# Attention scaled by each run's largest score in a chunk, one fused sum per tile; sort products ahead of the filters

### What is the reference?

```python
e = leaky_relu(alpha_s[src] + alpha_d[dst], 0.2)          # 4 heads
m = segment_max(e, dst)
p = exp(e - m[dst])
denom = segment_sum(p, dst)
alpha = p / (denom[dst] + 1e-16)
out = segment_sum(h[src] * alpha[:, :, None], dst)        # h: 4 heads x 32
...
W = (edge_attr @ Wd + bd) * (C * mask)[:, None]           # filters
agg = segment_sum(emb[z][row] * W, col)
```

### What was edited?

First pass: TensorE does the sort products of the chunk two back between the transposes and the filter products, in place of those of the chunk before behind the filters.

Attention: a chunk's scores are laid out by head, with the maximum carried in as column 0. One scan forward over all heads gives running maxima, one scan backward gives each run's largest score within the chunk, and all edges of the run are scaled by it. So only the carried row needs a rescaling; inside the chunk a row is kept or dropped by `keep01`. The weights are written by ScalarE's Exp into columns behind the features of `parts`, in PSUM; one product makes all weighted features, and one fused operation per edge sums features and weights together. The low masks of the item are one operation in place of seven; the factor `CSCALE` moves to ScalarE's masks.

```diff
+        parts = PS[:, 0:4, :].rearrange("p k c -> p (k c)")[:, 0:(CT + 1) * (D + HEADS)].rearrange("p (t w) -> p t w", w=D + HEADS)
...
-                        nc.scalar.activation(key_act[t - 1], key_act[t - 1], ACT.Relu, bias=small[:, 30:31], scale=-1.0).then_inc(key_ready, 1)
+                        nc.scalar.activation(key_act[t - 1], key_act[t - 1], ACT.Relu, bias=small[:, 31:32], scale=-CSCALE).then_inc(key_ready, 1)
...
-                            nc.scalar.activation(pc[:, :, :, 0:H], dc[:, :, :, 0:H], ACT.Exp).then_inc(soft_exp, 1)
+                            nc.scalar.activation(parts[:, :, D:D + H], dc[:, :, :], ACT.Exp).then_inc(soft_exp, 1)
...
                             ins.then_inc(ea_ps, 1)
+                            if not (first and b < 2):
+                                sort_chunk(c - 2, (b - 2) % SLOTS, first=first and b == 2)
                             pe.wait_ge(ea_sb, c + 1)
...
                             ins.then_inc(filt_ps, 1)
-                            if not (first and b == 0):
-                                sort_chunk(c - 1, (b - 1) % SLOTS, first=first and b == 1)
...
+                    sort_chunk(T // CT0 - 2, SLOTS - 2)
                     sort_chunk(T // CT0 - 1, SLOTS - 1, last=True)
...
-                for t in range(GE):
-                    ts(lo_hot[:, t, :], iota_n[:, 0:P], item_lo[:, t, bass.ds(item, 1)], CSCALE, ALU.is_equal, ALU.mult).then_inc(hot_ready, 1)
+                tt(lo_hot, iota_n[:, 0:P].unsqueeze(1).to_broadcast([P, GE, P]), item_lo[:, :, bass.ds(item, 1)].to_broadcast([P, GE, P]),
+                   ALU.is_equal).then_inc(hot_ready, GE)
...
-                        step(vec.tensor_copy(mb[:, 0, :], mb[:, ct, :]))
-                        after(step(tt(z, gr[:, :, D:D + H], adv, ALU.add)))
-                        after(step(vec.scalar_tensor_tensor(e, z, 0.2, z, ALU.mult, ALU.max)))
-                        for h in range(H):
-                            m = step(vec.tensor_tensor_scan(mb[:, 1:ct + 1, h], kM, e[:, :, h], mb[:, 0, h:h + 1], ALU.min, ALU.max))
...
-                        for h in range(H):
-                            m_den = step(vec.tensor_tensor_scan(sr[:, :, D + h], pc[:, 1, :, h], pc[:, 0, :, h],
-                                                                prev[:, D + h:D + h + 1], ALU.mult, ALU.add))
...
-                        for t in range(ct):
-                            if t % 2 == 0:
-                                two = gh[:, t:t + 2]
-                                m = step(tt(two, two, pc[:, 0, t:t + 2, 0:H].unsqueeze(3).to_broadcast([P, 2, H, C]), ALU.mult))
-                            p = (sr[:, t - 1, :] if t else prev)[:, 0:D]
-                            o = sr[:, t, 0:D]
-                            after(step(tt(hv(tmpr[:, :]), hv(p), pc[:, 1, t, 0:H].unsqueeze(2).to_broadcast([P, H, C]), ALU.mult)))
-                            ins = tt(o, tmpr[:, :], gr[:, t, 0:D], ALU.add)
-                            if t < ct - 1:
-                                after(step(ins))
+                        step(vec.tensor_copy(e[:, :, 0], top[:, :, ct]))
+                        step(vec.tensor_copy(by_head(keep_run)[:, :, 1:ct + 1], kM.unsqueeze(1).to_broadcast([P, H, ct])))
+                        after(step(tt(zc[:, :, :], swap(gr[:, :, D:D + H]), ad_e[:, 0:H, bass.ds(c * ct, ct)], ALU.add)))
+                        after(step(vec.scalar_tensor_tensor(e[:, :, 1:ct + 1], zc[:, :, :], 0.2, zc[:, :, :], ALU.mult, ALU.max)))
+                        after(step(vec.tensor_tensor_scan(top_yet[:, :], keep_run[:, 0:H * (ct + 1)], scores[:, :], -BIG, ALU.min, ALU.max)))
+
+                        after(step(vec.tensor_tensor_scan(top_run[:, ::-1], keep_run[:, 1:][:, ::-1], top_yet[:, ::-1], -BIG, ALU.min, ALU.max)))
+                        after(step(vec.scalar_tensor_tensor(dc[:, 0, :], e[:, :, 0], kM[:, 0:1], top[:, :, 1], ALU.min, ALU.subtract)))
+                        tt(swap(dc[:, 1:ct + 1, :]), e[:, :, 1:ct + 1], top[:, :, 1:ct + 1], ALU.subtract).then_inc(soft_arg, 1)
+                        step(vec.tensor_copy(swap(sr[:, :, D + H:D + 2 * H]), top[:, :, 1:ct + 1]))
...
+                        step(tt(hv(own(0)[:, 0:D]), hv(prev[:, 0:D]), parts[:, 0, D:D + H].unsqueeze(2).to_broadcast([P, H, C]), ALU.mult))
+                        step(tt(own(0)[:, D:], prev[:, D:D + H], parts[:, 0, D:D + H], ALU.mult))
+                        after(step(tt(feats(parts[:, 1:ct + 1, :]), feats(gr), parts[:, 1:ct + 1, D:D + H].unsqueeze(3).to_broadcast([P, ct, H, C]), ALU.mult)))
+                        ins = tt(own(0), own(0), parts[:, 1, :], ALU.add)
+                        for t in range(1, ct):
+                            after(step(ins))
+                            ins = fold(own(t), own(t - 1), one(keep01, t), parts[:, t + 1, :], ALU.mult, ALU.add)
                         ins.then_inc(chunk_done[b], 1)
```

More of the change, by code:

```diff
@@ L261, in program @@
         fxe = sb("fxe", [P, 2, 4])
[L262 to L268, removed]
+        zc = sb("zc", [P, 4, CT])
+        scores = sb("scores", [P, 4 * (CT + 1)])
+        top_yet = sb("top_yet", [P, 4 * (CT + 1)])
+        top_run = sb("top_run", [P, 4 * (CT + 1)])
+        keep_run = sb("keep_run", [P, 4 * (CT + 1) + 1])
+        dc = sb("dc", [P, CT + 1, 4])
         tmpg = GS[:, 2 * NP_ + 8 * NB * 4:2 * NP_ + 8 * NB * 4 + GB * D].rearrange("p (b d) -> p b d", d=D)
@@ L1389, in _ @@
             link(vec.memset(small[:, 30:31], 1.0))
+            link(vec.memset(small[:, 31:32], CSCALE))
+            link(vec.memset(keep_run[:, :], -BIG))
             link(vec.memset(S[SLOTS - 1][:, :], 0.0))
@@ L1394, in _ @@
             link(vec.memset(dV[:, 0:1], 0.0))
-            link(vec.memset(mbuf[:, :, :], 0.0))
+            link(vec.memset(top_run[:, :], 0.0))
             dve.wait_ge(edges_in, 64)
@@ L1869, in _ @@
                         link(vec.tensor_tensor_scan(ad_e[:, h, 0:T], keep01[:, :], rr[:, :, h], 0.0, ALU.mult, ALU.add))
-                per_chunk = {"first": 3 * ct - 1, "gat": 6 + 2 * H + 2 * ct + ct // 2 - 1}[kind]
+                per_chunk = {"first": 3 * ct - 1, "gat": ct + 10}[kind]
                 loop0 = count
@@ L1961, in chunk @@
-                        step(vec.tensor_copy(sr[:, :, D + H:D + 2 * H], mb[:, 1:ct + 1, :]))
-                        dve.wait_ge(soft_exp, (k - GAT1) * SLOTS * it + c + 1)
-                        for h in range(H):
-                            m_den = step(vec.tensor_tensor_scan(sr[:, :, D + h], pc[:, 1, :, h], pc[:, 0, :, h],
-                                                                prev[:, D + h:D + h + 1], ALU.mult, ALU.add))
-                        C = D // H
-                        gh = gr[:, :, 0:D].rearrange("p t (h c) -> p t h c", h=H)
@@ L1968, in chunk @@
-                        hv = lambda a: a.rearrange("p (h c) -> p h c", h=H)
-                        after(m_den)
-                        for t in range(ct):
-                            if t % 2 == 0:
-                                two = gh[:, t:t + 2]
-                                m = step(tt(two, two, pc[:, 0, t:t + 2, 0:H].unsqueeze(3).to_broadcast([P, 2, H, C]), ALU.mult))
-                            p = (sr[:, t - 1, :] if t else prev)[:, 0:D]
-                            o = sr[:, t, 0:D]
-                            after(step(tt(hv(tmpr[:, :]), hv(p), pc[:, 1, t, 0:H].unsqueeze(2).to_broadcast([P, H, C]), ALU.mult)))
-                            ins = tt(o, tmpr[:, :], gr[:, t, 0:D], ALU.add)
-                            if t < ct - 1:
-                                after(step(ins))
+                        C = D // H
@@ new lines, in chunk @@
+                        by_head = lambda a: a[:, 0:H * (ct + 1)].rearrange("p (h t) -> p h t", h=H)
+                        e, top = by_head(scores), by_head(top_run)
+                        swap = lambda a: a.rearrange("p t h -> p h t")
+                        step(vec.tensor_copy(e[:, :, 0], top[:, :, ct]))
+                        step(vec.tensor_copy(by_head(keep_run)[:, :, 1:ct + 1], kM.unsqueeze(1).to_broadcast([P, H, ct])))
+                        after(step(tt(zc[:, :, :], swap(gr[:, :, D:D + H]), ad_e[:, 0:H, bass.ds(c * ct, ct)], ALU.add)))
@@ new lines, in chunk @@
+                        tt(swap(dc[:, 1:ct + 1, :]), e[:, :, 1:ct + 1], top[:, :, 1:ct + 1], ALU.subtract).then_inc(soft_arg, 1)
+                        step(vec.tensor_copy(swap(sr[:, :, D + H:D + 2 * H]), top[:, :, 1:ct + 1]))
+                        dve.wait_ge(soft_exp, (k - GAT1) * SLOTS * it + c + 1)
+                        hv = lambda a: a.rearrange("p (h c) -> p h c", h=H)
+                        feats = lambda a: a[:, :, 0:D].rearrange("p t (h c) -> p t h c", h=H)
+                        own = lambda t: sr[:, t, 0:D + H]
```

### What does the profiler show before the change?

The page is one execution under the profiler, slowest core; times in us unless marked ns, Lnnn a source line. Parts: engine busy times, 40 slices in busy tenths (PEclk is TensorE's granted clock), DMA queues, the critical chain, the costliest instruction groups (busy, mean ns, idle before and its releaser), DMA issues.

```text
span 7016.1 us, 91525 instructions
## 1 busy us (share of the span) xinstructions
PE 4105.2 (59%) x17614; PEld 2163.3 (31%) x17778; DVE 5333.2 (76%) x14139; ACT 3686.1 (53%) x5811; POOL 3924.3 (56%) x3913
## 2 busy tenths in 40 slices
PE   1277777667768996897896223333133223229798
PEld 1144444334435554554554000000000000024444
DVE  7887777767778887887897688888588888776622
ACT  0288888634445554554554566666266666405300
POOL 4376766635564664664666777777577777420000
PEclk6577877778879997998998555555555555559899
DMA  4266666568867886886886333433233444364265
GB/s 136 89 222 215 222 214 215 181 183 262 259 215 219 251 255 175 257 257 190 246 267 193 108 114 114 124 111 117 75 114 115 127 116 121 105 267 150 103 234 206
DMA packets 591639, 1252.71 MB, mean 179 GB/s; under 512 B 98658, under 2 KB 318552, under 8 KB 577682
## 3 DMA queue, kind: packets, MB, share of 16 engines
q1 hardware_dynamic: 452642, 929.31, 39.2%
q0 software_dynamic: 138480, 318.26, 18.0%
HBM read 732.89 MB, written 815.78 MB: 221 GB/s over the span
## 4 chain that ended last, share of the span: by engine, by line
DVE 32%; PE 31%; issue 17%; DMA 7%; POOL 5%; ACT 4%; DVEq 3%; SPq 1%; ACTq 0%; POOLq 0%; PEldq 0%
PE PS L1126 11%; DVE GS L1379 6%; DVE tmpr L1379 5%; PE PS L1138 4%; DMA GS<-srt_src 4%; PE PS L1351 4%; PE PS L1154 3%; DVE X L1379 2%; POOL GS L697 2%; DVE xT L1814 2%; PE PS L1322 2%; PE PS L1212 2%; PE PS L1327 2%; DVE GS L1934 2%; ACT X L877 2%
## 5 line engine op out<-in xcount | busy, mean ns | idle before, releaser
L697 POOL DMA_INDIRECT GS<-table,idx x2352 | 2288.2, 973 | 977.4 <-issue 709.9
L1154 PE MATMUL PS<-X,xT 128*128 128x288 bf16 (+1 forms) x1484 | 627.4, 524 | 1490.0 <-ACT X L880 1379.2
L1126 PE MATMUL PS<-GS 128*128 128x512 fp8e4 x4992 | 1305.4, 401 | 101.7 <-issue 66.6
L1814 DVE TENSOR_TENSOR_SCAN xT<-GS,xT,PS 128x512 f32<-128x512 bf16 x828 | 1056.0, 1275 | 257.2 <-PE PS L1126 253.5
L903 ACT COPY GS<-PS 128x512 f32<-128x512 f32 x832 | 487.5, 586 | 881.3 <-PE PS L1138 833.7
L697 POOL DMA_INDIRECT R<-vrow,Hx x600 | 639.1, 1065 | 405.6 <-DMA vrow<-GS 230.3
L697 POOL DMA_INDIRECT ad_e<-vrow,Hx x600 | 647.8, 1080 | 349.7 <-issue 176.5
L889 ACT COPY GS<-GS 128x768 bf16 x832 | 691.3, 832 | 177.3 <-issue 108.8
L1154 PEld LDWEIGHTS PS<-X,xT 128*128 128x128 bf16 x1512 | 106.9, 109 | 2009.6 <-issue 1199.9
L877 ACT ACTIVATE X<-edges,key_col 128x800 bf16<-128x800 int16 x756 | 706.9, 948 | 3.5
L1138 PE MATMUL PS<-ident,xT 128*128 128x128 f32 x3328 | 573.5, 297 | 227.4 <-DVE xT L1814 227.2
(11 more groups left out here) (441 smaller groups left out, 6810.2 us busy)
## 6 DMA issues: line engine op xcount, KB each, us to landing
adj<-aggT SPq DMA_DIRECT2D x209, 1600.0 KB
vrow<-GS SPq DMA_DIRECT2D x832, 256.0 KB, 2.7
GS<-adj SPq DMA_DIRECT2D x100, 1600.0 KB, 7.6
runs<-GS SPq DMA_DIRECT2D x112, 952.0 KB, 4.8
GS<-srt_keep SPq DMA_DIRECT2D x208, 512.0 KB, 5.7
GS<-hot_rows SPq DMA_DIRECT2D x156, 512.0 KB, 7.7
runs<-GS SPq DMA_DIRECT2D x112, 448.0 KB, 3.6
runs_cf<-GS SPq DMA_DIRECT2D x112, 448.0 KB, 4.8
```

What stands on the lines that cost most here:

```text
L697: gp.indirect_dma_start(out=dst, out_offset=None, in_=src, in_offset=bass.IndirectOffsetOnAxis(ap=ix, axis=0)).then_inc(s, 16)
L1126: ins = nc.tensor.matmul(PS[:, i % 4, :], h_stage[i % 4][:, (m * SPLIT + q) * D:(m * SPLIT + q + 1) * D], hot[i % 8][:, m * GR:(m + 1) * G ...
L1154: ins = nc.tensor.matmul(PS[:, bank + j, 0:n_col], lo_hot[:, t, :], keys[t][:, 512 * j:512 * j + n_col], start=(t == 0), stop=(t == GE - 1))
L1814: vec.tensor_tensor_scan(V_sb[b], keep_row[i % 8], PS[:, b, :], V_sb[(i - 1) % 4][:, GR - 1:GR] if i else -BIG, ALU.min, ALU.max).then_inc ...
```

### What were the times without the change?

| | |
|---|---|
| median of 3 runs | 6,998.76 us (6,991.51 to 7,014.34) |
| profiled execution | 7,017.84 us, span 7,016.1 us |
| VectorE (DVE) busy | 5,333.2 us, 76% |
| TensorE (PE) busy | 4,105.2 us, 59% |
| GpSimd (POOL) busy | 3,924.3 us, 56% |
| ScalarE (ACT) busy | 3,686.1 us, 53% |
| VectorE product of two edges by their weights, 128x256 | 426 ns, 784 of them |
| VectorE fold with one operand in PSUM, 128x128 (first pass) | 342 ns |

### Faster or slower?

New time over old: 0.982, so faster.

The changed kernel takes 6,873.55 us in the median (6,868.82 to 6,877.46) against 6,995.95 us of the kernel before in the same measurement: a ratio of 0.982, 95% interval 0.9801 to 0.9839, some 122 us less. VectorE's busy time on the page fell from 5,333.2 to 4,828.5 us. So 505 us of VectorE's work left the kernel, and about a quarter of that left the time. The profiled execution has a span of 6,867.1 us.

A forecast was written before the change was run, and what follows sets the result against it. It took GpSimd's gathers and ScalarE's masks to bound the attention passes closely, and ScalarE's and GpSimd's waits to price the first pass. 6,999 less 88 (attention) and 65 (first pass) gave about 6,845 us; range 6,780 to 6,925.

The forecast's parts named there:

- most of the VectorE time saved would lie off the path: Attention passes: VectorE's work shrinks from some 17 us to about 12 a chunk, but little of it lies on the path.
- two other loops: Attention passes: ScalarE's masks with their products (15.8 us) and GpSimd's gathers with issue stand within 3% of the 18.14 us period.
- about 30 us of GpSimd's wait at each pass's end: End of an attention pass: GpSimd waits 53.7 us for VectorE's backlog; about 30 us of that comes back.
- the steady stretch: Attention passes before their end: can gain only the 11.9 us GpSimd waits for VectorE, about 14 us a pass.
- the sort products behind the transposes: First pass: with transposes ahead, copies of their results overlap the sort products; gain capped near 100 us, 65 taken.
- strongest rival: Gathers hold attention passes as they are; sort products 0.9 us later in 112 chunks delay VectorE: about 7,070 us; slower 0.03.
- attention term: Both attention passes together: about 88 us gained, from the steady stretch and the wait at each pass's end.
- first-pass term of 65 us: First pass: 65 us gained by putting transposes ahead of the sort products, leaving the pass about 1,070 us.

### Why was the prediction right in its range and wrong in one step?

The main cause of the gain is that VectorE's work per attention chunk fell below the time that GpSimd needs to issue the chunk's 14 gathers. VectorE was the slower of the two streams, at 18.3 us a chunk, with four full buffers of gathered rows ahead of it; now the gathers are, at 17.8 us. The number that shows it: 14 idle products (4.5 us) put back on VectorE in each chunk took the kernel from about 6,873 to 6,979 us (0.9983 of the time before), while 7 of them (2.3 us) left it at 6,873.47 us (0.9834, where the whole change has 0.982). With the attention part of the change alone the kernel took 6,860.9 us, 0.9807 of the time before, as much as with the whole.

- The prediction said that most of the VectorE time saved would lie off the path, since two other loops stood within 3% of the period. Right for GpSimd, which waited only 11.9 us in 875: VectorE was relieved of 505 us and the kernel of 122. The other loop, ScalarE's masks and their products, was given as 15.8 us, which is 13% below the period of 18.14 us. In the changed kernel VectorE waits 141 us in 800 for those products, but within the pass GpSimd never waits for VectorE, so they do not set the pace.
- It said that about 30 us of GpSimd's wait at each pass's end would come back with the backlog. Right, and a little too small: 53.73 us became 17.98, and 51.69 became 19.01, so 35.8 and 32.7 us.
- It said that the steady stretch could gain only the 11.9 us in 875 that GpSimd waited for VectorE, 14 us a pass. Too small: about 24.5 us. Over the whole passes that wait was 11.9 and 11.6 us, and it went. But the term had taken GpSimd's own rate as fixed, and the mean gather fell from 984 to 968 ns in the first pass and from 980 to 971 in the second, 19.2 us in all, with 7.0 us less between the gathers. Together the attention passes gained 117 us in the traces, where 88 were forecast.
- It said that the sort products behind the transposes would save 65 us in the first pass, because ScalarE waited 113.6 us in 800 for the transposes and GpSimd 74.9 us for buffers. This step failed. With that order alone the kernel took 1.0007 of the time before (0.9997 to 1.0018), and ScalarE waited 108 us in 750 at its next instruction. The prediction had read the waits of ScalarE and GpSimd as the path, though both ended in VectorE, whose idle rows it did not add up: 628.7 us busy and 171.2 us idle are all of the 800, and most of the idle time is a stall at each turn of its loop. With 9 turns in place of 27 the kernel took 6,801.92 us, and the first pass became 73.7 us shorter.
- Its strongest rival was a slower kernel, with the sort products 0.9 us later in each of 112 chunks, at about 7,070 us. These figures give 101 us, so 7,100 us; no such loss was measured with the order alone.

So 6,845 us was forecast and 6,873.55 measured, inside the range of 6,780 to 6,925. That is in part luck: an attention term 29 us too small made up for some of a first-pass term of 65 us, of which nothing came from the new order. In the changed kernel's trace the first pass is 9.9 us shorter, but it is 9 us shorter with the attention part alone too. Some 8 us of that are VectorE's unchanged operations, which took 2.6 ns less each; why they did stays open.

Also open: which of the attention edits matters. The wide product, the fused sums, the two scans and the single low mask were not run apart. Since 2.3 us of VectorE's time a chunk can be added for some 10 us in all, not all of them are needed for most of the gain.

### What carries over to other kernels?

Where one engine fills buffers and another empties them, work taken from the slower one pays until it has become the faster one, and hardly beyond: add up busy, issue and waits of each of the two over the same stretch before pricing an edit, and look at the wait at the end of the pass, where the backlog shows. An engine that waits is no evidence of what sets the pace: follow its wait to the engine that waits for nobody, and see what that one's idle time is. Moving a wait to another instruction of the same engine changes nothing while what it waits for in the end arrives no sooner.

### What did the runs show of the hardware?

A turn of VectorE's loop is dear: 18 turns fewer shortened the first pass by 73.7 us, 4.1 us a turn, with the work the same. The two gaps at a turn add up to 6.4 us in the mean of the trace; with fewer turns GpSimd's busy and issue time filled the pass, so not all of them came back. The Trainium skill, "Runtime: NRT & Kernel Launch", section "Instruction fetch mechanics", says that a taken branch to a target outside the instructions already held stalls the engine until they are fetched; the trace agrees with a stall at the turn (2.21 us there are put down to issue). The rows of the DMA queue for instructions, in the changed kernel and with 9 turns in place of 27, fit it too (packets, MB, share):

```profile
q14 instruction: 346, 2.83, 0.1%
q14 instruction: 293, 2.40, 0.1%
```

That is 53 packets fewer for 18 turns, about three a turn. That the engine stood still for these packets is not shown.

A gather's mean time on GpSimd was not the same in all kernels. Over the first and the second attention pass it was 984 and 980 ns before, 968 and 971 after the change, 979 and 979 with 14 added products a chunk, and 977 and 970 with 7. The Trainium skill, "SBUF — State Buffer", section "SBUF: two separate sides", describes a pair of SBUF ports that VectorE and GpSimd lock against each other, for a VectorE operation with two SBUF inputs, as the added products are, only against a GpSimd operation that reads SBUF. Longer gathers beside a busier VectorE would fit that, but with 7 products only the first pass has them (977 against 970 ns), and no run here shows that this is the cause. It is small, 1 to 2%.

A 128-wide operation of VectorE with one operand in PSUM took 341 ns in the first pass, a fold of the same width from SBUF 338, and each fused sum of 132 with a row from PSUM 351: the PSUM operand cost VectorE next to nothing here.
